# B rows by broadcast DMA in the state-space stage, and the attention product computed transposed in six local layers

**Profile.** How to read it: one execution, slowest core, us unless ns; L and a number is a source line. 1 busy time by engine, 2 the same in 40 slices (tenths; PEclk the granted TensorE clock), 3 DMA queues, 4 the chain that set the end, 5 groups by cost and what they waited for, 6 DMA issues and landing times. The chain is left out here.

```text
span 3098.5 us, 73215 instructions
## 1 busy us (share of the span) xinstructions
PE 2718.8 (88%) x25483; PEld 1682.2 (54%) x25483; DVE 2205.4 (71%) x4517; ACT 1975.6 (64%) x4859; POOL 1611.7 (52%) x2080
## 2 busy tenths in 40 slices
PE   4888888646777599999999999999999999999994
PEld 2232332212222177777777767777777777776761
DVE  3877776447777587777777767777777777777763
ACT  1567666426555377777777767776777777777761
POOL 0000000006666577666677667676667666666640
PEclk6899998858888799999999999999999999999995
DMA  4010011000000121122222221222212211222110
GB/s 137 1 25 13 13 25 55 2 0 0 0 1 1 40 55 48 49 69 55 54 51 66 57 53 49 56 68 54 51 48 75 56 49 48 69 56 50 47 41 17
DMA packets 156861, 132.04 MB, mean 43 GB/s; under 512 B 41654, under 2 KB 148212, under 8 KB 156276
## 3 DMA queue, kind: packets, MB, share of 16 engines
q1 hardware_dynamic: 156500, 127.36, 15.8%
HBM read 29.54 MB, written 8.39 MB: 12 GB/s over the span
## 5 line engine op out<-in xcount | busy, mean ns | idle before, releaser
L1603 POOL TENSOR_TENSOR lo_TB<-lo_TB,lo_RB 128x512 f32<-128x512 f32 x384 | 487.1, 1269 | 237.2 <-DVE lo_TB L1959 235.0
L1609 POOL TENSOR_TENSOR lo_TB<-lo_TB,lo_A 128x512 f32<-128x512 f32 x384 | 400.8, 1044 | 279.1 <-ACT lo_A L1865 279.0
L1840 ACT ACTIVATE lo_PR<-ps,lo_NM 128x96 f32<-128x96 f32 x1536 | 397.6, 343 | 165.2 <-DVE lo_NM L1970 164.8
L605 DVE TENSOR_REDUCE ac_PM<-ps 128x1 f32<-128x512 f32 (+3 forms) x640 | 351.7, 604 | 145.8 <-PE ps L468 82.4
L1699 PE MATMUL ps<-lo_W,lo_XS 128*128 128x512 f32 x768 | 396.4, 598 | 34.0 <-DMA lo_W<-in_L_ffn_Wqkv 14.4
L586 ACT ACTIVATE ac_PT<-ps 128x1024 f32<-128x1024 f32 (+1 forms) x320 | 275.2, 895 | 149.2 <-PE ps L492 83.7
L1858 ACT ACTIVATE lo_PTS<-ps 96x512 f32<-96x512 f32 x384 | 225.4, 587 | 114.4 <-PE ps L1712 114.3
L1848 ACT ACTIVATE lo_OTS<-ps 128x256 f32<-128x256 f32 x384 | 148.1, 386 | 229.4 <-PE ps L1691 226.3
L1955 DVE TENSOR_TENSOR lo_RB<-ps,lo_TAB 128x512 f32<-128x512 f32 x384 | 261.8, 682 | 42.4 <-POOL lo_TAB L1619 29.9
L1959 DVE TENSOR_TENSOR lo_TB<-ps,lo_TAB 128x512 f32<-128x512 f32 x384 | 262.4, 683 | 39.3 <-PE ps L1705 39.3
L1619 POOL TENSOR_TENSOR lo_TAB<-lo_ROPE,lo_QS 128x256 f32<-128x256 f32 x384 | 279.5, 728 | 11.6 <-DMA lo_QS<-in_L_ffn_k_scale 11.6
(11 more groups left out here) (233 smaller groups left out, 5947.6 us busy)
## 6 DMA issues: line engine op xcount, KB each, us to landing
lo_VB<-lo_VT SPq DMA_DIRECT2D x384, 97.5 KB, 2.2
lo_VA<-lo_VT SPq DMA_DIRECT2D x384, 65.0 KB, 1.9
lo_VA<-lo_VT SPq DMA_DIRECT2D x384, 32.5 KB, 1.9
lo_XS<-xa SPq DMA_DIRECT2D x192, 32.0 KB, 1.9
lo_W<-in_L_ffn_Wqkv SPq DMA_DIRECT2D x24, 256.0 KB, 3.1
lo_XS<-xb SPq DMA_DIRECT2D x48, 128.0 KB, 2.4
ac_QS<-q_stack SPq DMA_DIRECT2D x16, 224.0 KB
ac_KS<-k_stack SPq DMA_DIRECT2D x16, 224.0 KB
```

The lines of the kernel that those rows point to most:

```text
L605: dve.tensor_reduce(PM[:, st % 2, j, i, h:h + 1], bank("p1", k)[:, 0:w], AX.X, ALU.max, negate=True).then_inc(s.p1_maxed, 1)
L1603: pool.tensor_tensor(TB[:, par, :], TB[:, par, :], RB[:, par, :], ALU.add).then_inc(s.rotated, 1)
L1609: pool.tensor_tensor(tb, tb, A[:, par, :].unsqueeze(2).to_broadcast([P, 2 * GH, DH]), ALU.mult).then_inc(s.scaled, 1)
L1840: m = act.activation(PR[:, par, h, :], s_bank[:, h % 2, (h // 2) * SPAN:(h // 2 + 1) * SPAN], ACT.Exp, bias=NM[:, par, h:h + 1])
```

**Old kernel.**

| | before |
|---|---|
| median of 3 runs | 3103.99 us |
| profiled execution, its own time | 3100.31 us |
| span in the profile | 3098.5 us |
| TensorE busy | 2718.8 us (88%) |
| VectorE busy | 2205.4 us (71%) |
| ScalarE busy | 1975.6 us (64%) |
| GpSimd busy | 1611.7 us (52%) |

**Reference program.**

```python
# state-space block, for u1 and u2; n = 16 states, d = 128 channels
delta = softplus((dbc[..., :r]) @ W_dt + b_dt)
Bmat, Cmat = dbc[..., r:r+n], dbc[..., r+n:]
dA  = exp(einsum('bld,dn->bldn', delta, A))
dBu = einsum('bld,bln,bld->bldn', delta, Bmat, u)
h = dA_t * h + dBu_t                    # for every token t
y = einsum('bdn,bn->bd', h, C_t)
# local layers: 6 times, 16 heads of 64, windows of 32 tokens that also see the window before
q = l2norm(q) * qs;  k = l2norm(k) * ksc;  q, k = rotary(q), rotary(k)
attn = softmax(where(mask, -max, q @ k.T * 8));  out = attn @ v
x = out @ Wo + x
x = (a * gelu(gate)) @ W2 + b2 + x      # a, gate = split(layernorm(shift(x)) @ W1 + b1)
```

**Patch.** State-space stage: the 16 rows of B are written from SBUF to a DRAM buffer once a chunk, and a DMA per unit reads one row back into all 128 partitions of one of six buffers. `spread_b` on TensorE and `keep_b` on ScalarE are gone; the copy `carry` goes from GpSimd to ScalarE; the decay has three banks instead of two, the preparing products have two instead of one; the places of the preparing work among the units are new constants, and that work is split into smaller parts. The final chunk is stored by DMA.

Local layers: the product with V has V as the stationary operand and so yields the transposed result; `turn_out` is gone. The probabilities are normalised before their transpose: VectorE adds them up and takes the reciprocal, GpSimd multiplies. The norm of q is no longer multiplied into q on GpSimd but enters as the scale of the exponential, with a bias computed on GpSimd. The rotary tables are held for one head and read repeatedly, built once a tile. The root in the feed-forward part goes from GpSimd to ScalarE, the gain into a product, its bias to ScalarE, and the down projection of a chunk is issued a chunk later. The causal stage is the same in both kernels.

```diff
 def ssm_phase(nc, c, x3, w):
+    b_rows = nc.dram_tensor("b_rows", (CHUNKS, STATES, 2, CH), F32, kind="Internal").ap()
-        B_BANK, C_BANK, DA_BANK = (0, 1), (2, 3), (4, 5)
-        y_bank, pre = c.ps[:, 6, :], c.ps[:, 7, :]
+        C_BANK, DA_BANK, PRE_BANK = (0, 1), (2, 3, 4), (6, 7)
+        @block.sync
+        def _(sp):
+            for at in range(-B_AHEAD, ALL_UNITS):
+                g = at + B_AHEAD
+                if g < ALL_UNITS:
+                    b, i = g // UNITS_SSM, g % UNITS_SSM
+                    if i == 0:
+                        reach(sp, s.states, 2 * b + 2)
+                        sp.dma_start(b_rows[b], BCF[BROW:BROW + STATES, :, :]).then_inc(rows[b], 16)
+                        sp.wait_ge(rows[b], 16)
+                    reach(sp, s.dbu_done, g - B_AHEAD + 1)
+                    sp.dma_start(BS[:, g % B_AHEAD, :], b_rows[b, i % STATES, i // STATES:i // STATES + 1, :].broadcast_to([P, CH]))\
+                      .then_inc(b_loaded[g % B_AHEAD], 16)
...
             def times_b(g):
-                reach(pool, s.bs_done, g + 1)
+                pool.wait_ge(b_loaded[g % B_AHEAD], 16 * (g // B_AHEAD + 1))
...
-            def keep_b(g):
-                reach(act, s.b_done, g + 1)
-                reach(act, s.dbu_done, g - 2)
-                act.activation(BS[:, g % 3, :], c.ps[:, B_BANK[g % 2], :], ACT.Copy).then_inc(s.bs_done, 1)
             def decay(g):
-                reach(act, s.scanned, g - 1)
+                reach(act, s.scanned, g - 2)
...
 def local_phase(...):
             def attend(G, n, par, g, slot, p, ffn):
                 need(pe, s.pt_kept, G + 1)
+                need(pe, s.ot_kept, G)
...
-                for h in range(GH):
-                    for b, v in enumerate((VA, VB)):
-                        m = pe.matmul(c.ps[HALF * b:HALF * (b + 1), O_B, h * VCOLS:(h + 1) * VCOLS],
-                                      PTS[0:SPAN, par, h * P + HALF * b:h * P + HALF * (b + 1)],
-                                      v[0:SPAN, slot, g, h, :], start=True, stop=True, skip_group_check=True)
+                for i in range(2):
+                    for b, v in enumerate((VA, VB)):
+                        for a in range(2):
+                            h = 2 * i + a
+                            m = pe.matmul(ot_bank[DH * a:DH * (a + 1), i, HALF * b:HALF * (b + 1)], v[0:SPAN, slot, g, h, :],
+                                          PTS[0:SPAN, par, h * P + HALF * b:h * P + HALF * (b + 1)],
+                                          start=True, stop=True, skip_group_check=True)
-            def turn_out(G, par):
...
-                for b in range(2):
-                    m = pe.transpose(ot_bank[:, b * P:(b + 1) * P], ON[:, par, b * P:(b + 1) * P], c.ident[:, :])
-                m.then_inc(s.o_turned, 1)
             def pturn(G, par):
-                need(pe, s.exped, G + 1)
+                need(pe, s.p_scaled, G + 1)
...
-            def exps(G, par):
-                need(act, s.maxed, G + 1)
+            def exps(G, par, g):
+                need(act, s.biased, G + 1)
                 need(act, s.p_turned, G - 1)
                 for h in range(GH):
                     m = act.activation(PR[:, par, h, :], s_bank[:, h % 2, (h // 2) * SPAN:(h // 2 + 1) * SPAN], ACT.Exp,
-                                       bias=NM[:, par, h:h + 1])
+                                       scale=A[:, g, h:h + 1], bias=NB[:, par, h:h + 1])
-            def weight(G, par):
-                need(dve, s.recipd, G + 1)
-                need(dve, s.o_turned, G - 1)
-                dve.tensor_tensor(ON[:, par, :].rearrange("p (h e) -> p h e", h=GH), o_bank[:, :, 0:DH],
-                                  RI[:, :].unsqueeze(2).to_broadcast([P, GH, DH]), ALU.mult).then_inc(s.o_kept, 1)
+            def total(G, par):
+                need(dve, s.exped, G + 1)
+                need(dve, s.recipd, G - 1)
+                dve.tensor_reduce(TOTAL[:, par, :], PR[:, par, :, :], AX.X, ALU.add).then_inc(s.totaled, 1)
+            def bias(G, par, g):
+                need(pool, s.maxed, G + 1)
+                need(pool, s.exped, G - 1)
+                pool.tensor_tensor(NB[:, par, :], NM[:, par, :], A[:, g, 0:GH], ALU.mult).then_inc(s.biased, 1)
+            def weight(G, par):
+                need(pool, s.recipd, G + 1)
+                pool.tensor_tensor(PR[:, par, :, :], PR[:, par, :, :], RI[:, par, :].unsqueeze(2).to_broadcast([P, GH, SPAN]),
+                                   ALU.mult).then_inc(s.p_scaled, 1)
             # the step of TensorE in the local layers
             def step(k, j, g, p=None, ffn=None):
...
-                if within(G):
-                    turn_out(G, g % 2)
                 if ffn is not None and p < PIECES:
+                    need(pe, s.ot_kept, G)
                     piece(p, ffn)
                 if within(G + 4):
                     turn(G + 4, g % 2)
-                if within(G + 2):
-                    pturn(G + 2, g % 2)
-                if within(G) and g == GROUPS - 1:
-                    project(n, k)
+                if within(G + 1):
+                    pturn(G + 1, (g + 1) % 2)
+                if within(G - 1) and g == 0:
+                    project(n - 1)
                 if within(G + 3):
                     score(G + 3, (g + 3) % 4, (k % CHUNKS) * 4 + j + (g + 3) // 4)
-                if within(G + 1):
-                    attend(G + 1, n + (g + 1) // 4, (g + 1) % 2, (g + 1) % 4, (j + (g + 1) // 4) % 2, p, ffn)
+                if within(G):
+                    attend(G, n, g % 2, g, j % 2, p, ffn)
```

More of the change, by code:

```diff
@@ L947, in _ @@
             gate(0)
+            pool.wait_ge(s.gate, 1)
             low(0)
@@ L1062, in _ @@
                 states(0, k)
-            for at in range(-2, ALL_UNITS + 3):
+            for at in range(-1, ALL_UNITS + 3):
                 b, i = at // UNITS_SSM, at % UNITS_SSM
[L1065 to L1090, removed]
+                if 0 <= at + 1 < ALL_UNITS:
+                    spread_c(at + 1)
+                if at >= 2 and at - 2 < ALL_UNITS:
+                    gather(at - 2)
+                nb, pb = b + 1, b - 1
+                if at >= 0 and nb < CHUNKS:
+                    if i == MEAN1:
+                        mean1(nb)
+                    if i == VAR1:
+                        var1(nb)
+                if 0 <= pb < CHUNKS - 1 and i == MEAN2:
+                    mean2(pb)
+                if at >= 0 and nb < CHUNKS and i == PROJ:
+                    proj(nb)
+                if 0 <= pb < CHUNKS - 1 and i == VAR2:
+                    var2(pb)
+                if at >= 0 and nb < CHUNKS:
+                    for k in range(2):
+                        if i == BRANCH[k]:
+                            branch(nb, k)
+                        if i == RANK[k]:
+                            rank(nb, k)
+                        if i == STEP[k]:
+                            step_size(nb, k)
+                        if i == STATE[k]:
+                            states(nb, k)
             mean2(CHUNKS - 1)
@@ L1152, in soft_log, with soft_abs @@
-            def soft_log(b, part):
-                reach(act, s.vexp, 2 * b + part + 1)
-                act.activation(VA[:, :, :], VA[:, :, :], ACT.Ln, bias=1.0).then_inc(s.vlog, 1)
+                name = ("fc%d", "dl%d")[part] % k
+                filled(name, b)
+                act.activation(VB[:, k, :], pre(name, b), ACT.Identity,
+                               bias=VEC[:, 3 + part + 3 * k:4 + part + 3 * k]).then_inc(leaves(name, b), 1)
+            def soft_abs(b, part, k):
+                left_by(act, ("fc%d", "dl%d")[part] % k, b)
+                act.activation(VA[:, k, :], VB[:, k, :], ACT.Abs).then_inc(s.vabs, 1)
@@ L1156, in keep_rank, with soft_exp, soft_log @@
+            def soft_exp(b, part, k):
+                reach(act, s.vabs, 4 * b + 2 * part + k + 1)
+                act.activation(VA[:, k, :], VA[:, k, :], ACT.Exp, scale=-1.0).then_inc(s.vexp, 1)
+            def soft_log(b, part, k):
+                reach(act, s.vexp, 4 * b + 2 * part + k + 1)
+                act.activation(VA[:, k, :], VA[:, k, :], ACT.Ln, bias=1.0).then_inc(s.vlog, 1)
             def keep_rank(b, k):
                 filled("dt%d" % k, b)
-                act.activation(DT[:, k, :], pre[0:DT_RANK, :], ACT.Identity, bias=BX[:, k:k + 1]).then_inc(s.pre_left, 1)
@@ L1192, in _ @@
             keep_proj(0)
-            for k in range(2):
-                keep_v(0, 0, k)
-            soft_abs(0, 0)
-            soft_exp(0, 0)
-            soft_log(0, 0)
-            sigmoid_exp(0)
-            sigmoid_log(0)
-            for k in range(2):
-                keep_rank(0, k)
-            for k in range(2):
-                keep_v(0, 1, k)
-            soft_abs(0, 1)
-            soft_exp(0, 1)
-            soft_log(0, 1)
-            for k in range(2):
+            sigmoid_abs(0)
+            for part in range(2):
+                for k in range(2):
```

(124 more changed lines are left out.)

473 lines of the change are left out of this document (219 added, 254 removed).

**Predicted.** TensorE was taken to bound the local layers, VectorE's scan, product and idle time the state-space units. From 3104 us, 130 us (local layers) and 45 us (state-space) were subtracted, giving 2929 us, range 2890 to 2995.

**After the run.** Faster: a run takes 6.1% less time than it did.

The changed kernel takes 2920.8 us, the median of 4 runs (2913.93 to 2923.75), against 3107.99 us for the kernel before on the same chip. The ratio is 0.9394, with a 95% interval of 0.9377 to 0.9411: 0.0606 x 3108 = 188 us less.

What follows compares the result with a forecast made beforehand.

Steps and rivals of the forecast that it cites:

- both bounds: Local layers: TensorE sets the pace; state-space units: VectorE's scan and product, 1.95 of 2.67 us, plus 0.60 us idle.
- two sizes: Forecast gains: 130 us from the local layers and 45 us from the state-space stage.
- the waits: Local layers: the longer softmax chain costs some waits, so 130 us is taken instead of 147.
- The step that was mis-sized in the local layers: Local layers: removing two TensorE transposes of the result saves 0.38 us a group, 147 us over 384 groups.
- two thirds of the 0.60 us of idle time: State-space stage: this share of VectorE's idle time before the scan goes, 0.4 x 128 = 50 us.
- doubts about the clock: State-space stage: at half clock two 681 ns passes of the gathering product would fill the unit; 45 us taken.
- The rival: Local layers: softmax chain over three engines adds 0.7 us TensorE wait a group, 269 us; about 3195 us; slower: 0.03.
- bounded at 4.3 us a group: Local layers: VectorE's 3.8 us plus a full 0.56 us reduction stays under the 4.7 us TensorE would need.

**Why the prediction was right.**

The forecast was 2929 us, 130 us from the local layers and 45 us from the state-space stage. The kernel takes 2920.8 us; the traces give 114 us to the first and 73 us to the second (67.5 us among the scans, 5.7 us ahead of them). The direction and both bounds were right, and two sizes were off in opposite directions.

The time came out within 8 us of the forecast and the gain within 13 us (188 against 175, the kernel before being at 3108 us here), and part of that is luck: in the local layers the transposes were over-priced by 63 us and the waits were wrong by 47 us the other way, and the 16 us that remain stand against the 28 us that the state-space stage gave beyond its forecast.

**The main cause.** In the local layers TensorE is the engine that sets the end, and the change took two transposes a group from it. It was busy for 97.5% of 2220 to 3020 us at full granted clock before, and it is busy for 99% of 2220 to 2820 us after. From the first to the last result the six layers take 1811 instead of 1925 us. Of these 114 us, 84 are the transposes: a step without a feed-forward product takes 3.63 instead of 3.85 us, and by the start times every block of it is as long as before within 2 ns, but for the 218 ns of the two transposes. Two runs bear this out from below. With two transposes put back into the changed kernel it took 57 us more; the value projection behind them was then 0.10 us shorter a step. The kernel before with its own two left out took 65 us less; 0.05 us a step came back, with a semaphore instruction in their place. The other 30 us are waits. In the state-space stage the cause is the broadcast DMA: with B spread by TensorE and copied by ScalarE again the stage took 54.6 us more (316.3 against 261.7 us), while the third bank for the decay made no difference (ratio 0.9397 with two banks, 0.9394 with three).

**The step that was mis-sized in the local layers.** The prediction priced the two transposes at 0.38 us a group, the busy time of their row (60.9 us over 159 groups), and got 147 us. On TensorE that is too much, since a product is booked until its modelled end while the next has long begun. In the timeline of the kernel before, four transposes stand from 1905.15 to 1905.58 us, when the next ones start: 0.11 us each, and so 0.22 us a pair. That makes 84 us. The Trainium skill, page "Perfetto Trace Analysis", section "Identifying the Most-Contended Engine", says that the busy share of matmuls is not a good measure of how close a kernel is to roofline, because pipelined instructions look smaller in the trace. It does not speak of the price of one instruction, and here the row looks larger: the put-back pairs were booked at 0.44 us and cost 0.18.

**The waits went the other way.** The prediction took 17 us off for new waits in the longer softmax chain. That chain cost nothing that can be seen: the plain step of 3.63 us equals the old one less its transposes. The waits became shorter instead, by 30 us, and 28 of them can be placed.

The first part, 24 x (1.58 - 0.87) = 17 us, is at the Gelu. ScalarE is away for 4.2 us there; before, the step of TensorE behind it took 1.6 us beyond its work; after, the down products of the chunk before stand beside the Gelu, and it is 0.9 us. With these products moved to another step the kernel took 119 us more: TensorE stood idle for 3.18 us a chunk, and the granted clock then was 0.50 for 6.8 us. That shows that the new place is needed in the new order; that it accounts for the whole fall from 1.6 to 0.9 us is argued, not shown.

The second part, 11 us, is in one step a layer, the second of its second chunk (not in the first layer). It took 5.0 to 8.1 us before instead of 3.85, and has no such wait after. Timeline view, kernel before:

```profile
1807.28 1.79 SPq L1519 DMA_DIRECT2D lo_W<-in_L_ffn_W  x1
...
1814.36 1.14 SPq L1533 DMA_DIRECT2D lo_XS<-xa  x2
...
1816.82 1.32 PE L1699 MATMUL ps<-lo_W,lo_XS 128*128 128x512 f32 x2 [2.34 <-DMA lo_XS<-xa]
```

and kernel after:

```profile
1700.86 1.23 SPq L1575 DMA_DIRECT2D lo_XS<-xa  x2
...
1706.12 1.02 PE L1735 MATMUL ps<-lo_W,lo_XS 128*128 128x512 f32 x2
...
1707.57 0.58 SPq L1557 DMA_DIRECT2D lo_W<-in_L_ffn_W  x1
```

SyncE (SPq) issues the transfers in order. Before, it issued the layer's feed-forward weights and biases first, from 1807.28 to 1814.32 us, and the next tile of the input only behind them, so that TensorE waited 2.34 us for that tile; in this place the granted clock was 0.50 for 3.4 us as well. The changed kernel issues the tile first. No run changed this order alone.

**The state-space stage was under-priced.** The prediction let two thirds of the 0.60 us of idle time a unit go, 50 us, and took 45 us, for doubts about the clock. VectorE's idle time between first and last scan went from 69.2 to 13.3 us, 56 us less. Two terms were missing: VectorE's busy time fell by 11.6 us (260.1 to 248.5), about 6 us of it the casts that split B and C, which went to ScalarE or away, and the way to the first scan by 5.7 us. A unit takes 261.8 / 127 = 2.06 us instead of 2.59. The prediction named ScalarE's decay and GpSimd's product as what the scan waited for; the run with B put back shows one path behind it, TensorE's spread, the copy, then the product.

**The doubt about the clock.** The prediction feared that half clock would fill the unit with two passes of the gathering product. Half clock is still granted in parts of the chunks (0.90 on the mean, 0.88 before). Scans more than half of whose time falls into such stretches follow each other in 2.25 us on the mean, against 2.01 us elsewhere; before it was 3.23 against 2.43. How much of that is the clock and how much the preparing work that falls there was not separated. With the spread of B put back it was 3.15 against 2.36, so it is with the spread gone that the half clock no longer fills the unit.

**The rival.** The way to a slower kernel, 0.7 us of new TensorE waits a group in the chain from the maximum to the transpose, did not come. VectorE was bounded at 4.3 us a group and took 481.9 / 127 = 3.8; ScalarE is the one that came near, with 495.6 / 127 = 3.9 us of the 4.7 us that a group takes.

**What to carry to other kernels.**

Price an instruction on TensorE by the distance from its start to the next start in the timeline and not by its busy time: here that gives 0.22 us a pair instead of 0.38, and 84 us instead of 147. When an operand reaches the engine that sets the pace through a chain of in-order engines, look at the chain from its waiting end backwards; here replacing the whole chain by a DMA several units ahead gave 55 us, and once that was done another buffer at its last link gave nothing. Where one engine must leave its turn for a long operation, put a block of the other engine's independent work beside it, and look at the granted clock behind every wait that comes back. In a queue that issues transfers in order, put those that the leading engine needs next ahead of the long row of weights.

**What the runs showed of the hardware that was not expected.**

The exponential with a per-partition scale beside its per-partition bias takes 435 ns instead of 343 for the same 96 elements. Lines view, kernel before (2220 to 3020 us) and kernel after (2220 to 2820 us):

```profile
L1840 ACT ACTIVATE lo_PR<-ps,lo_NM 128x96 f32<-128x96 f32 x631 | 163.4, 343 | 67.5 <-DVE lo_NM L1970 67.3
```

```profile
L1880 ACT ACTIVATE lo_PR<-ps,lo_NB,lo_A 128x96 f32<-128x96 f32 x506 | 177.0, 435 | 2.0
```

Four a group and 384 groups make 1536 x 0.092 = 141 us more on ScalarE. It cost nothing, since ScalarE does not set the pace there, but it is the largest addition to ScalarE's busy time, which rose by 92 us in all although the copies of B (128 x 0.596 = 76 us) are gone. The Trainium skill, page "ScalarE: Activation LUTs", section "What ACT_TABLE_LOAD costs", gives about 93 ns for each such operand; this trace agrees, with 92 ns.

The broadcast of one 2 KB row into 128 partitions, 256 KB a unit, landed 3.3 us after its issue in the median (2.9 to 5.1), with 127 GB/s over the stage, and no scan or product waited for it.
